# Ten probability tiles, half as wide block keys, and cross-attention scores on 32-row tiles

## The chip, the cores and the metric

The kernel runs on one core of a Trainium2 chip. The metric is the device time of one execution in microseconds. Five engines work side by side, each through a list of its own: TensorE (PE; its weight loads are shown apart, as PEld), VectorE (DVE), ScalarE (ACT), GpSimd (POOL) and SyncE (SP), which here issues the transfers. They wait for each other by semaphores only.

## What is computed

Two transformer layers over x of shape (4, 512, 256) with 16 heads of 16. Layer 0 normalizes x, attends to a context of 64 rows (192 wide, normalized too), adds the projection, and runs an MLP with an exact gelu over 1024 hidden units. Layer 1 has weights that are first rounded to 8 bits per tensor; it runs self-attention over the 512 rows, cross-attention to the raw context, and a gated MLP with a tanh gelu. In short:

```python
x = x + attend(ln1(x) @ Wq, ln2(ctx) @ Wk, ln2(ctx) @ Wv) @ Wproj + bproj
x = x + gelu(ln3(x) @ W1 + b1) @ W2 + b2
n = lnA(x)
x = x + attend(n @ q1, n @ k1, n @ v1) @ o1 + o1_b
x = x + attend(lnB(x) @ q2, ctx @ k2, ctx @ v2) @ o2 + o2_b
h, g = split(lnC(x) @ ff1 + ff1_b)
x = x + (h * gelu_tanh(g)) @ ff2 + ff2_b
```

attend is a softmax over the keys per head, with a scale of 1/4 on the scores.

## The kernel before

The four batches run as four interleaved streams. The work is cut into some 2000 tasks, such as `max:xa:0:1` of batch 2, on one engine each. `graph` (line 79) lists the tasks with an assumed cost, what they depend on, the PSUM banks that they claim or free, and what they take from a small stock; `PLACE` (line 485) gives every task a place in one common order; `order` (line 366) walks that order and gives each engine its list and each task its banks and slots. The lists are static: the program only follows them, with waits where data or a bank comes from another engine. Where the list leaves TensorE idle in the plan for over 0.59 us, `order` puts in a warm task: dummy transposes of a unit matrix into a free bank (line 1672).

A large operand is carried as a high and a low part, so most products are two or three matmuls into one bank. Attention takes three steps. A max step (`max`) multiplies queries by keys, and VectorE takes the largest score per row and head (lines 2167 and 2172). Its negative is transposed (`neg`) and enters the second product as extra rows. An exp step (`exp`) multiplies again, keys by queries, and ScalarE writes exp of it as probabilities (line 2038). A val step (`val`) multiplies these by the values; a column of ones yields the sum.

Probabilities lie in `probs`, a ring of eight tiles of 128 x 512 numbers, of which an exp fills two and a val reads four. In self-attention a unit is two exps and a val, and the graph lets an exp of unit i start when the val of unit i - 2 is done. One attention at a time holds the ring.

Cross-attention (`xa` in layer 0, `xb` in layer 1) has 64 keys only. GpSimd (line 1626) spreads the keys into `kcb`: for each half m of the heads a 128 x 256 tile in which each head's 16 rows meet only its own 64 columns, and zeros elsewhere. Four heads lie in 64 rows, so a max step is a product of 64-row tiles, two at a time, at rows 0 and 64, each into 256 columns:

```python
for n, (ql, kl) in enumerate(((0, 0), (1, 0), (0, 1))):
    for r in range(2):
        p_ = slice(64 * r, 64 * r + 64)
        mm = nc.tensor.matmul(o[:, r, i * 256:i * 256 + 256], qx[p_, ql, t * 128:t * 128 + 128],
                              kcb[b % 2][p_, m, kl, :], start=(n == 0), stop=(n == 2),
```

A task covers two of the four row blocks t of a half m: twelve matmuls into two banks, then one reduction. There are four tasks in an instance and eight instances. The exp step of cross-attention already uses four 32-row tiles (line 1816), with a part of `kcb`. ScalarE loads another table when it goes from exp to one of the gelus or back (ACT_TABLE_LOAD).

## Time and profile before

| | us |
|---|---|
| three runs, median | 632.35 |
| lowest, highest | 630.35, 633.64 |
| profiled execution, its own time | 633.86 |
| its span, first to last instruction | 632.1 |
| TensorE busy in it (95%) | 601.2 |
| VectorE busy (79%) | 496.2 |
| ScalarE busy (62%) | 394.6 |
| GpSimd busy (27%) | 169.4 |

The profile is one execution. Busy time of TensorE is time with at least one matmul under way, so tiles that work side by side count once, and the ends of matmuls are modelled. A row's "idle before" tells how long the engine had waited ahead of those instructions, and for whom.

### The profile page before, as it was taken

How to read it: one execution, taken by the hardware profiler on the slowest of the kernel's cores; microseconds unless marked ns; L12 is line 12 of the kernel's file. 1: busy time of each engine (PE TensorE's matmuls, PEld its weight loads, DVE VectorE, ACT ScalarE, POOL GpSimd, SP SyncE). 2: the span in 40 equal slices, each digit the busy share in tenths (PEclk: the TensorE clock that was granted, in tenths of full speed). 3: DMA queues.
4: the chain of work that ended last, by engine and by line, in shares of the span. 5: the costliest groups of instructions: out<-in, count | busy, mean ns of one | idle time of the engine just before them, and what ended most of it. 6: DMA issues, size and time to landing. Idle time of an engine off the chain costs nothing.

```text
span 632.1 us, 11969 instructions
## 1 busy us (share of the span) xinstructions
PE 601.2 (95%) x4394; PEld 427.1 (68%) x4394; DVE 496.2 (79%) x894; ACT 394.6 (62%) x543; POOL 169.4 (27%) x196
## 2 busy tenths in 40 slices
PE   6999899999999999999999999999999999999996
PEld 6878789788877764254434456788865535778885
DVE  6989985856679799998998876666699974676754
ACT  3764854565656648857776887655635587636542
POOL 4532628422180000027001089304000050211200
PEclk8999999999999999989999999999999889999999
DMA  7313000000381259503650000000462002000010
GB/s 246 134 30 119 8 2 1 13 1 12 122 235 29 75 143 276 149 2 124 179 105 3 4 3 3 1 1 2 150 202 52 5 2 68 2 2 1 1 34 34
DMA packets 21376, 40.68 MB, mean 64 GB/s; under 512 B 2656, under 2 KB 8448, under 8 KB 21056
## 3 DMA queue, kind: packets, MB, share of 16 engines
q1 hardware_dynamic: 21320, 39.91, 21.4%
q8 instruction: 37, 0.61, 0.4%
q14 instruction: 19, 0.16, 0.1%
HBM read 24.93 MB, written 14.97 MB: 63 GB/s over the span
## 4 chain that ended last, share of the span: by engine, by line
PE 66%; DVE 24%; issue 4%; ACT 2%; DMA 2%; POOL 1%; SPq 1%; DVEq 0%; POOLq 0%
PE banks L1654 26%; PE banks L1915 11%; DVE negmax L2167 10%; PE banks L1839 4%; PE banks L1774 3%; PE banks L1759 3%; PE banks L1801 3%; PE banks L1672 3%; DVE rowz L2134 3%; PE banks L1724 3%; PE banks L1865 2%; PE banks L1874 2%; DVE six L2123 2%; PE banks L1854 2%; PE banks L1816 1%
## 5 line engine op out<-in xcount | busy, mean ns | idle before, releaser
L2038 ACT ACTIVATE probs<-banks 128x1024 f32<-128x1024 f32 x160 | 156.2, 1026 | 40.4 <-PE banks L1801 28.1
L2167 DVE TENSOR_REDUCE negmax<-banks 128x2 f32<-128x1024 f32 x128 | 150.9, 1217 | 9.3 <-PE banks L1759 8.8
L1598 POOL TENSOR_SCALAR vareps<-meanvar 128x4 f32<-128x4 f32 x20 | 4.8, 241 | 279.4 <-DVE meanvar L2126 279.0
L1619 POOL TENSOR_TENSOR x<-x,rows 128x256 f32<-128x256 f32 x80 | 62.1, 813 | 52.4 <-DVE rowz L2134 52.4
L1839 PE MATMUL banks<-probs,vx 128*32 128x512 f32 x512 | 68.4, 612 | 0.1
L2248 DVE TENSOR_TENSOR hid_lo<-hid,hid_hi 128x512 fp32r<-128x512 f32 x64 | 45.2, 706 | 29.7 <-ACT hid_hi L2068 29.4
L1759 PE MATMUL banks<-k_stack,q_stack 48*128 48x512 f32 x256 | 54.8, 453 | 4.2 <-DVE negmax L2167 2.1
L1801 PEld LDWEIGHTS banks<-q_stack,k_stack 50*128 50x128 f32 x256 | 23.8, 184 | 51.7 <-issue 47.8
L1801 PE MATMUL banks<-q_stack,k_stack 50*128 50x512 f32 x256 | 54.8, 457 | 2.8 <-DVE negmax L2167 1.5
L2068 ACT CAST hid_hi<-hid 128x512 fp32r<-128x512 f32 x64 | 39.7, 620 | 25.6 <-DVE hid L2241 24.6
L1654 PE MATMUL banks<-hiT,wn_b 128*128 128x512 f32 x128 | 51.2, 400 | 0.6 <-DVE negmax L2167 0.6
L1654 PE MATMUL banks<-loT,wn_b 128*128 128x512 f32 x128 | 50.5, 395 | 0.0
L2172 DVE TENSOR_REDUCE negmax<-banks 128x16 f32<-128x1024 f32 x32 | 37.4, 1216 | 13.7 <-PE banks L1774 13.6
L2060 ACT ACTIVATE hid<-banks,vec 128x512 f32<-128x512 f32 x32 | 22.0, 689 | 40.5 <-PE banks L1654 40.3
L1759 PEld LDWEIGHTS banks<-k_stack,q_stack 48*128 48x128 f32 x256 | 24.0, 184 | 28.9 <-issue 25.8
L1969 ACT ACTIVATE full_t<-banks,vec 128x512 f32<-128x512 f32 x40 | 30.5, 776 | 19.6 <-PE banks L1724 19.5
L1672 PE MATMUL banks<-ident 128*128 128x128 f32 x270 | 40.0, 300 | 1.5 <-POOL ident L1586 1.5
L1672 PEld LDWEIGHTS banks<-ident 128*128 128x128 f32 x270 | 36.8, 212 | 6.2 <-issue 4.3
L2134 DVE TENSOR_SCALAR rowz<-x,meanvar,rstd 128x256 f32<-128x256 f32 x80 | 32.8, 472 | 8.6 <-POOL rstd L1601 6.9
L2063 ACT ACTIVATE hid<-banks,vec,qs 128x512 f32<-128x512 f32 x32 | 24.8, 776 | 23.5 <-PE banks L1654 23.5
L2140 DVE TENSOR_TENSOR loT<-full_t,hiT 128x512 fp32r<-128x512 f32 x40 | 31.6, 807 | 8.8 <-ACT hiT L1975 8.6
L1915 PE MATMUL banks<-w_mlp_hi,hid_hi 128*128 128x256 f32 x128 | 37.4, 292 | 0.0
(186 smaller groups left out, 1415.3 us busy)
## 6 DMA issues: line engine op xcount, KB each, us to landing
q_stack<-q_sa SPq DMA_DIRECT2D x32, 192.0 KB, 4.3
k_stack<-k_sa SPq DMA_DIRECT2D x32, 192.0 KB, 4.0
q_sa<-qx_rows SPq DMA_DIRECT2D x8, 512.0 KB, 2.8
k_sa<-k_parts SPq DMA_DIRECT2D x8, 512.0 KB, 3.3
raw1b<-in_w_dram SPq DMA_DIRECT2D x6, 512.0 KB, 5.3
x<-in_x_dram SPq DMA_DIRECT2D x4, 512.0 KB, 7.3
raw<-in_w_dram SPq DMA_DIRECT2D x2, 1024.0 KB, 9.8
raw1a<-in_w_dram SPq DMA_DIRECT2D x8, 256.0 KB, 3.0
```

Of the source, the lines that this page charges most:

```text
L1619: nc.gpsimd.tensor_tensor(xs[b][:, t, :], xs[b][:, t, :], rows[:, r, :], ALU.add).then_inc(S(f"biased{b}"), 1)
L1654: last = nc.tensor.matmul(out_, lhs, rhs, start=(i == 0), stop=(i == len(pairs) - 1))
L1672: nc.tensor.matmul(o[:, 0:128], ident[:], ident[:], start=True, stop=True)
L1759: mm = nc.tensor.matmul(o[:, par, :], q_stack[b % 2][r:r + 3 * HD, hp, t * 128:t * 128 + 128], k_stack[b % 2][r:r + 3 * HD, hp, :], start= ...
L1801: mm = nc.tensor.matmul(o[:, par, :], k_stack[b % 2][r:r + 3 * HD + 2, hp, kt * 128:kt * 128 + 128], q_stack[b % 2][r:r + 3 * HD + 2, hp, ...
L1839: mm = nc.tensor.matmul(bank(pv)[VW * j:VW * j + VW, :], vx[b % 2][:, kt, h * VS:h * VS + VW], probs[:, (first + j) % NP, :], start=(kt == ...
L1915: mm = nc.tensor.matmul(o, a_, w_, start=(m == 0 and i == 0 and t % 2 == 0), stop=(m == M - 1 and i == len(ps_) - 1), skip_group_check=True)
L2038: nc.scalar.activation(probs[:, first % NP:first % NP + 2, :], o, ACT.Exp, scale=SCALE).then_inc(release((st, b)), 1)
L2068: nc.scalar.copy(hid_hi[:, m % 2, :], hid[work(LNS[int(name[-1])][-1], b)][:, m % 2, :]).then_inc(S("hid_hi"), 1)
L2134: nc.vector.tensor_scalar(rowz[w][:, t, :], xs[b][:, t, :], meanvar[b][:, t, 0:1], rstd[b][:, t:t + 1], ALU.subtract, ALU.mult).then_inc(S ...
L2167: nc.vector.tensor_reduce(negmax[b][:, t, c:c + 3:2], o, AX.X, ALU.max, negate=True).then_inc(release((st, b)), 1)
L2248: nc.vector.tensor_tensor(hid_lo[w][:, m % 2, :], hid[w][:, m % 2, :], hid_hi[:, m % 2, :], ALU.subtract).then_inc(S("hid_lo"), 1)
```

## The change

1. `NP` goes from 8 to 10: ten tiles in the ring. In self-attention, exp 0 of unit i waits for the val of unit i - 3, and exp 1 for that of unit i - 2.
2. `kcb` halves from 256 to 128 columns: each 32-row group has two heads, so a row needs two blocks of 64. The mask that GpSimd multiplies by goes from four columns to two. This frees the room of two tiles.
3. The max step of cross-attention is one task for a half m: four 32-row tiles over all four row blocks, 48 matmuls with 128 moving columns each, into four banks that are claimed together. Two reductions of 128 x 1024 follow, as before, now one for two row groups each.
4. The exp step of cross-attention reads the narrower `kcb` whole; its matmuls keep their shapes.
5. `PLACE` is written anew, for all engines. Its numbers count in one order, 0 to 2035 before and 0 to 2019 after. Read along TensorE, the tile shape changes 283 times before and 273 times after. Read along ScalarE, exp and gelu change places ten times before and eight times after (the first exp and gelu counted).

```diff
-NP = 8
+NP = 10
...
-        return "rows64" if rest[0] == "sa" else "rows64" if name == "max" else "rows32"
+        return "rows64" if rest[0] == "sa" else "rows32" if name == "max" else "rows32"
...
-                    ([(PE, "val:sa:%d:%d" % units[i - 2], b)] if i >= 2 and jp == 0 else []),
+                    ([(PE, "val:sa:%d:%d" % units[i - 3 + jp], b)] if i >= 3 - jp else []),
...
-        ("exp:sa", 0): (617, 623, 625, 626, 720, 727, 733, 740, 743, 744, 758, 759, 768, 770, 779, 783, 786, 788,
+        ("exp:sa", 0): (685, 702, 714, 715, 721, 723, 732, 735, 742, 746, 754, 755, 756, 770, 772, 778, 780, 788,
...
-        ("mlp0", 2): (591, 594, 631, 639, 653, 665, 673, 680),
+        ("mlp0", 2): (575, 578, 588, 599, 620, 643, 658, 671),
...
-        ("down0", 2): (610, 619, 652, 664, 672, 679, 700, 701),
+        ("down0", 2): (586, 598, 619, 631, 632, 670, 682, 689),
...
-    kcb = [new(f"kcb{i}", [128, 2, 2, 4 * NK], F32R) for i in range(2)]
+    kcb = [new(f"kcb{i}", [128, 2, 2, 2 * NK], F32R) for i in range(2)]
...
-    mask = new("mask", [128, 4])
+    mask = new("mask", [128, 2])
...
                 elif name == "max":
-                    inst, m, t2 = rest[0], int(rest[1]), int(rest[2])
+                    inst, m = rest[0], int(rest[1])
                     qx = q_low[work(inst, b)][m]
                     drained(pe, (f"q:{inst}:{m}", b))
                     pe.wait_ge(S("kcb_set"), 2 * kc_count(inst, b))
-                    o = claim(pe, (st, b))
-                    for i in range(2):
-                        t = 2 * t2 + i
+                    pairs = [(f"max:{inst}:{m}:{r}", b) for r in range(2)]
+                    o = [claim(pe, key) for key in pairs]
+                    for t in range(T):
                         for n, (ql, kl) in enumerate(((0, 0), (1, 0), (0, 1))):
-                            for r in range(2):
-                                p_ = slice(64 * r, 64 * r + 64)
-                                mm = nc.tensor.matmul(o[:, r, i * 256:i * 256 + 256], qx[p_, ql, t * 128:t * 128 + 128],
+                            for g in range(4):
+                                p_, a_ = slice(32 * g, 32 * g + 32), t * 128
+                                mm = nc.tensor.matmul(o[g // 2][:, g % 2, a_:a_ + 128], qx[p_, ql, a_:a_ + 128],
                                                       kcb[b % 2][p_, m, kl, :], start=(n == 0), stop=(n == 2),
-                                                      tile_position=(64 * r, 0))
-                    mm.then_inc(done((st, b)), 1)
+                                                      tile_position=(32 * g, 0))
+                                if t == T - 1 and n == 2 and g % 2:
+                                    mm.then_inc(done(pairs[g // 2]), 1)
...
-                                p_, a_ = slice(32 * g, 32 * g + 32), g % 2 * 128
-                                nc.tensor.matmul(o[g // 2][:, g % 2, :], kcb[b % 2][p_, m, kl, a_:a_ + 128], qx[p_, ql, :],
+                                p_ = slice(32 * g, 32 * g + 32)
+                                nc.tensor.matmul(o[g // 2][:, g % 2, :], kcb[b % 2][p_, m, kl, :], qx[p_, ql, :],
...
-                    m, t2 = int(rest[1]), int(rest[2])
+                    m, r = int(rest[1]), int(rest[2])
                     o = filled(dve, (st, b))
                     nc.vector.tensor_reduce(
-                        negmax[b][:, 2 * t2:2 * t2 + 2, :].rearrange("p i (r c) -> p r i c", r=2)[:, :, :, 4 * m:4 * m + 4],
-                        o.rearrange("p r (i h k) -> p r i h k", i=2, k=NK), AX.X, ALU.max, negate=True).then_inc(
+                        negmax[b][:, :, 8 * r + 4 * m:8 * r + 4 * m + 4].rearrange("p t (i a) -> p i t a", i=2),
+                        o.rearrange("p i (t a k) -> p i t a k", t=T, k=NK), AX.X, ALU.max, negate=True).then_inc(
```

## Rows read from the trace of the kernel before

**Rows 1.** The page: busy us and share; busy tenths in 40 equal slices.
```profile
PE 601.2 (95%) x4394; PEld 427.1 (68%) x4394; DVE 496.2 (79%) x894; ACT 394.6 (62%) x543; POOL 169.4 (27%) x196
...
PE   6999899999999999999999999999999999999996
...
DVE  6989985856679799998998876666699974676754
```

**Rows 2.** The page: the chain that ended last, shares of the span by engine.
```profile
PE 66%; DVE 24%; issue 4%; ACT 2%; DMA 2%; POOL 1%; SPq 1%; DVEq 0%; POOLq 0%
```

**Rows 3.** Stages: from:to, length, busy PE PEld DVE ACT POOL (instructions), clock, DMA.
```profile
62.00:178.00 116.00, 113.51 (x897) 96.35 (x881) 84.11 (x198) 71.36 (x113) 50.38 (x52) 1.00 0.10 30
...
232.00:304.00 72.00, 67.92 (x434) 30.49 (x430) 67.21 (x110) 54.86 (x67) 16.98 (x18) 0.98 0.53 149
304.00:370.00 66.00, 63.12 (x417) 28.18 (x416) 59.33 (x81) 51.65 (x62) 6.50 (x8) 1.00 0.24 58
370.00:464.00 94.00, 91.85 (x726) 71.90 (x724) 65.28 (x127) 58.53 (x85) 38.28 (x37) 1.00 0.11 35
464.00:534.00 70.00, 65.89 (x434) 35.69 (x436) 57.67 (x79) 45.64 (x55) 8.80 (x12) 0.95 0.23 62
```

**Rows 4.** Groups by line: count | busy us, mean ns | idle before, releaser.
```profile
L1672 PE MATMUL banks<-ident 128*128 128x128 f32 x270 | 40.0, 300 | 1.5 <-POOL ident L1586 1.5
...
L1626 POOL TENSOR_TENSOR kcb<-kc,mask 128x512 fp32r<-128x512 f32 x16 | 16.6, 1058 | 20.7 <-DVE kc L2111 20.7
...
L1774 PEld LDWEIGHTS banks<-kcb,qx_rows 64*128 64x128 f32 x192 | 12.8, 186 | 2.5 <-issue 2.0 <-DVE qx_rows L2160 0.2
```

**Rows 5.** Timeline, batch 0's cross-attention scores: start us, length us, what, count.
```profile
25.73 1.43 PEld L1774 LDWEIGHTS banks<-kcb,qx_rows 64*128 64x128 f32 x24 [0.36 <-issue]
```

**Rows 6.** Timeline: full-array transposes, then loads of 32-row tiles.
```profile
30.84 1.20 PEld L1672 LDWEIGHTS banks<-ident 128*128 128x128 f32 x10
...
34.69 0.56 PEld L1816 LDWEIGHTS banks<-qx_rows,kcb 32*128 32x128 f32 x12 [0.15 <-issue]
...
35.27 0.22 PEld L1820 LDWEIGHTS banks<-negT,sel 32*128 32x128 f32 x4
```

**Rows 7.** Short stretches, columns as in rows 3: a round's start; the densest stretch.
```profile
34.71:34.74 0.03, 0.03 (x5) 0.03 (x4) 0.03 (x1) 0.03 (x2) 0.00 (x0) 1.00 0.00 0
...
61.17:62.58 1.41, 1.41 (x33) 0.72 (x37) 1.41 (x2) 0.34 (x1) 0.14 (x1) 1.00 0.00 0
```

**Rows 8.** Timeline of VectorE, batch 0's four reductions.
```profile
26.73 4.62 DVE L2172 TENSOR_REDUCE negmax<-banks 128x16 f32<-128x1024 f32 x4 [0.42 <-PE banks L1774]
```

**Rows 9.** Waits: engine and line, whom it waited for, us in total, times, longest.
```profile
ACT probs L2038 <- PE banks L1801: 28.1, 38, 3.5
...
DVE negmax L2172 <- PE banks L1774: 13.6, 7, 3.7
...
PEld banks L1839 <- ACT probs L2038: 2.7, 6, 1.0
...
ACT L2038 <- PE banks L1839: 1.0, 1, 1.0
```

**Rows 10.** Timeline of TensorE across a change of tile shape.
```profile
230.95 0.39 PE L1654 MATMUL banks<-hiT,wn_a 128*128 128x512 f32 x1
231.18 0.40 PE L1654 MATMUL banks<-loT,wn_a 128*128 128x512 f32 x1
231.51 0.73 PE L1759 MATMUL banks<-k_stack,q_stack 48*128 48x512 f32 x4
```

**Rows 11.** Timeline of ScalarE: the two table loads around batch 0's early exps.
```profile
201.97 1.28 ACT L2038 ACT_TABLE_LOAD   x1
...
207.67 1.28 ACT L2060 ACT_TABLE_LOAD   x1
```

**Rows 12.** Stages around these loads, columns as in rows 3.
```profile
204.00:212.00 8.00, 7.31 (x35) 4.54 (x34) 5.92 (x8) 7.40 (x10) 0.00 (x0) 1.00 0.00 0
212.00:220.00 8.00, 8.00 (x48) 5.98 (x47) 6.38 (x8) 2.62 (x6) 0.00 (x0) 1.00 0.49 147
```

More of the change, by code:

```diff
@@ L290, in cross_attention @@
         for m in range(F):
-            for t2 in range(2):
-                st = f"max:{inst}:{m}:{t2}"
-                add(PE, st, b, 0.72, PE_LAT, [(DVE_, f"ql:{inst}:{m}", b), (POOL_, f"ck:{inst}", b)],
-                    claim=[(st, b, 0), (st, b, 1)])
-                add(DVE_, st, b, WIDE_MAX, DVE_LAT, [(PE, st, b)], free=[(st, b, 0), (st, b, 1)])
+            both = [f"max:{inst}:{m}:{r}" for r in range(2)]
+            step = add(PE, both[0], b, 1.29, PE_LAT, [(DVE_, f"ql:{inst}:{m}", b), (POOL_, f"ck:{inst}", b)],
+                       claim=[(st, b, i) for st in both for i in range(2)])
+            for st in both:
+                add(DVE_, st, b, WIDE_MAX, DVE_LAT, [step], free=[(st, b, 0), (st, b, 1)])
         st = f"neg:{inst}"
@@ L666 @@
-        ("val:xb", 3): (1872, 1884),
+        ("ck:xa", 1): (94,),
+        ("ck:xa", 2): (140,),
+        ("ck:xa", 3): (188,),
+        ("ck:xb", 0): (345,),
+        ("ck:xb", 1): (404,),
+        ("ck:xb", 2): (1317,),
+        ("ck:xb", 3): (1371,),
+        ("ctx:xa", 0): (13,),
+        ("ctx:xa", 1): (83,),
+        ("ctx:xa", 2): (128,),
+        ("ctx:xa", 3): (162,),
+        ("ctx:xb", 0): (241,),
+        ("ctx:xb", 1): (357,),
+        ("ctx:xb", 2): (469,),
+        ("ctx:xb", 3): (1352,),
@@ L819 @@
[L819 to L821 removed]
+        ("ck:xa", 0): (36,),
+        ("ck:xa", 1): (116,),
+        ("ck:xa", 2): (149,),
+        ("ck:xa", 3): (205,),
+        ("ck:xb", 0): (348,),
+        ("ck:xb", 1): (508,),
+        ("ck:xb", 2): (1319,),
+        ("ck:xb", 3): (1372,),
+        ("ctx:xa", 0): (14,),
+        ("ctx:xa", 1): (84,),
+        ("ctx:xa", 2): (129,),
+        ("ctx:xa", 3): (169,),
+        ("ctx:xb", 0): (242,),
@@ new lines @@
+        ("q:xb", 3): (1830, 1833),
+        ("v:sa", 0): (561, 514),
+        ("v:sa", 1): (710, 891),
+        ("v:sa", 2): (1024, 1037),
+        ("v:sa", 3): (1516, 1579),
+        ("val:sa", 0): (745, 787, 831, 865),
+        ("val:sa", 1): (935, 1006, 1066, 1112),
+        ("val:sa", 2): (1176, 1238, 1288, 1295),
+        ("val:sa", 3): (1651, 1703, 1749, 1775),
+        ("val:xa", 0): (113, 115),
+        ("val:xa", 1): (186, 189),
+        ("val:xa", 2): (240, 239),
+        ("val:xa", 3): (400, 399),
@@ new lines @@
+        ("free:sa", 2): (1038,),
+        ("free:sa", 3): (1580,),
+        ("kl:sa", 0): (493, 590),
+        ("kl:sa", 1): (633, 760),
+        ("kl:sa", 2): (933, 1000),
+        ("kl:sa", 3): (1495, 1610),
+        ("kr:sa", 0): (528, 533, 591, 592),
+        ("kr:sa", 1): (694, 696, 790, 855),
+        ("kr:sa", 2): (948, 988, 1067, 1054),
+        ("kr:sa", 3): (1510, 1540, 1622, 1643),
+        ("load", 0): (7,),
+        ("load", 1): (19,),
+        ("load", 2): (39,),
+        ("load", 3): (48,),
```

918 lines of the change are left out of this document (432 added, 486 removed), and 276 rows, old and new, of the table PLACE.

## The prediction

> **What bounds the kernel now.** I read the page first. TensorE is busy 95% of the span and VectorE 79%, and the slices show that they change places: VectorE stands at 8 or 9 in the slices from 221 to 332 us (a slice is 15.8 us) and at 6 in those from 379 to 458, where TensorE is at 9 throughout [rows 1]. The chain that ended last says the same in shares: 66% on TensorE, 24% on VectorE [rows 2]. The table by stages then gives the sizes: from 62 to 178 us TensorE is busy 113.5 of 116 us, from 370 to 464 it is 91.9 of 94; from 232 to 304 VectorE is at 67.2 of 72 and TensorE at 67.9, both nearly full [rows 3]. So an edit pays where it shortens TensorE's own stream, and a shorter wait on ScalarE or GpSimd pays only in the few places where TensorE stands still. TensorE's busy time also holds 40.0 us of dummy transposes (the warm tasks, L1672), which fill idle time [rows 4]. With the 30.9 us it shows idle, some 71 us of TensorE's time computes nothing; a part of that is the start and the end (TensorE is at 6 in the first slice). That pool is what a different order can draw on.
>
> **The change part by part.**
>
> Cross-attention scores, TensorE. Before: eight instances (four batches, two layers), 48 matmuls each, two 64-row tiles side by side: 24 rounds of two. After: 96 matmuls each, four 32-row tiles side by side: 24 rounds of four, each with half the moving columns. The rounds of before are 0.113 us apart: 24 loads in 1.43 us, one load 0.186 us, so (1.43 - 0.186) / 11 for the eleven steps between twelve rounds [rows 4, 5]. Would half the columns shorten a round? Full-array transposes that move just 128 columns also come 0.11 to 0.12 us apart (10 loads in 1.20 us), so a load of 128 columns, and not the moving side, sets this step [rows 6]. Would four row groups load one after the other? Four loads of the 32-row kind take 0.22 us together against 0.186 for one, and twelve of them 0.56 us: they run side by side [rows 6]. So 192 rounds stay 192 rounds at 0.113 us: 21.7 us before and after, a change of 0. Bounds: no gain, because the load's 0.11 us stays; a loss of 9.1 us by the first rival below.
> Here a rule of the Trainium skill speaks against the change. "TensorE: Matmul & The Clock Gate", section "Back-to-back issue gap", gives a stream of load and matmul pairs some 81 ns a pair at 128 moving columns. By it 48 pairs would want 3.9 us, an estimate from that page, 2.5 more than the trace's rounds, and the sum would end near 670 us. The trace is against it where four row groups work side by side: twelve pairs of 32-row tiles are loaded in 0.56 us, 47 ns a pair, with columns four times as many [rows 6], and four loads and four matmuls are under way within 0.05 us of the first [rows 6, 7]. So the rule gets no more than the chance of rival 5.
>
> VectorE's reductions. Before, a reduction of 1024 columns could begin after 6 rounds; now both of a pair begin after 12, so the first is 6 x 0.113 = 0.68 us later. In batch 0 four reductions run back to back from 26.73 us and end the stage's wait [rows 8]: there it costs +0.68 us. VectorE waits for these scores 13.6 us over 7 times [rows 9]; most of these lie where TensorE has other work. I take two places, +1.3 us; bounds 0 and 16 x 0.68 = +10.9 us.
>
> Changes of tiling. Read along TensorE's order, the tile shape changes 283 times before and 273 times after: vals of self-attention now stand in pairs more often, and each cross-attention max is one task instead of two. One change: matmuls of one shape follow each other by 0.23 us (230.95 to 231.18), across the change by 0.33 (231.18 to 231.51), and the load that can't be drawn ahead adds some 0.1 us to the first matmul (two pairs take 0.73, where 0.23 + 0.40 would do) [rows 10]. That is 0.2 us each, 2.0 us in ten. By the chain's 66% on TensorE I count -1.3 us; bounds 0 and 10 x 0.33 = -3.3.
>
> ScalarE's tables. The exp tasks of self-attention's batch 0 stood in the middle of batch 2's first MLP; now all of that MLP's gelus come before them. Ten changes between exp and gelu become eight: the loads at 201.97 and 207.67 us go, 1.28 us each [rows 11]. ScalarE has room there (7.4 of 8 us, then 2.6 of the next 8); what TensorE lost is its idle time from 204 to 212 us, 0.69 us [rows 12]. So -0.7 us; bounds 0 and -2.6. The four exps that move behind, 4.1 us of ScalarE, land where it is at 54.9 of 72 us [rows 3]; they fit.
>
> The ring of ten. Exp 0 of a unit now waits for the val three units back instead of two. The waits it could shorten: ScalarE for a val 1.0 us once, TensorE's val for an exp 2.7 us in 6 [rows 9]. The larger wait, 28.1 us of exp for its scores on L1801, is TensorE being late and not the ring [rows 9]. I take -1.0 us; bounds 0 and -3.7.
>
> GpSimd's block keys. 16 operations of 1.06 us on 512 elements become 256 wide: between half, 0.53 us, and the same [rows 4]. That saves up to 8.5 us of an engine at 27% [rows 1] whose result lies ready before its scores are wanted in every stage but perhaps one: 0, at most -0.5. The mask's two columns fewer are nothing.
>
> The order itself. Every engine's list is written anew, and this is the part that no row prices. The large plan is unchanged, counted along the common order: when the last down product of batch 2's first MLP is issued, 28 self-attention maxes have been issued instead of 27; at the end of batch 1's self-attention 84 instead of 82; at that of batch 2 they are level. So VectorE's full stretch neither moves nor shrinks, and only small gaps differ. From the pool of 71 us I take 2%, -1.4 us, by choice. Bounds -6 and +5: the granted clock of 0.98 in one stage of 72 us and 0.95 in one of 70 [rows 3] is half speed for some 3 and 7 us, and where a new order leaves a gap such a stretch comes or goes.
>
> Sum: 0 + 1.3 - 1.3 - 0.7 - 1.0 - 1.4 = -3.1 us. The profiled execution took 633.86 us (span 632.1 and 1.8 around it): 630.8. It lies 1.5 us above the median of the three runs, 632.35, and the forecast goes by that: 629.3 us.
>
> **The rivals.**
> 1. Issue. A half's 96 instructions (48 loads, 48 matmuls) must come at 14 ns each to keep 0.113 us a round. The densest long stretch before holds 70 in 1.41 us, 20 ns each [rows 7]; nothing faster over so many is shown, though short bursts are far faster. At 20 ns a half takes 1.93 us instead of 1.36: 16 x 0.57 = +9.1 us, 638.4 us with the other terms. It decides from 16 ns on, where the gain of 3.1 us is eaten (3.1 / 16 / 96 = 2 ns). For it: that no stretch is denser. Against: that stretch was itself held up by its matmuls.
> 2. The late first reduction with its four banks at once: slower. Place: the sixteen halves of cross-attention. Price 0.68 us each, when VectorE has nothing else and TensorE waits for its result. Two are counted; five more (3.4 us) eat the gain, from ten more on it is slower by over 0.5%, and with all sixteen it is 629.3 + 14 x 0.68 = 638.8 us. For it: the 13.6 us that VectorE waits for exactly these scores [rows 9]. Against: that is 7 waits of 32, and TensorE has MLP or self-attention work beside most. The Trainium skill, "TensorEngine Tiling", section "Gotcha 1: PSUM Pressure", warns of the same: row tiles write to different banks, so that more of them are held at a time.
> 3. No net effect: the stretch from 232 to 370 us is held by VectorE's reductions of self-attention, none of which the change touches, and TensorE's saved moments turn into dummy transposes: 632 us. For it: VectorE at 67.2 of 72 us and 59.3 of 66 [rows 3]. Against: the saved tiling changes lie as well in the stretches that TensorE holds.
> 4. The new order draws more from the pool of 71 us, 8% instead of 2%: 625 us. For it: a ring that no longer ties exps to vals so closely. Against: the large plan is the same.
> 5. The change doesn't do what it says: four 32-row tiles load in turn. A round then takes 4 x 0.11 us and the kernel 192 x 0.33 = 63 us more, 693 us. The rows of the cross-attention exps exclude it but for a hundredth [rows 6].
>
> **How the numbers follow.** Forecast (626 to 631.5 us) 0.40; rival 1, 0.07; rival 2, 0.12; rival 3, 0.25; rival 4, 0.15; rival 5, 0.01. What a measurement of this kernel can tell from no change is about 0.5%, 3.2 us: 629.2 and 635.5 are the borders. Faster: rival 4 and somewhat over half of the forecast's own range, 0.39. Within: the rest of that range and most of rival 3, 0.39. Slower: rivals 1, 2 and 5 and a little of rival 3, 0.22. The range for 8 in 10 is 622 to 637 us: down to three us beyond rival 4, up into rivals 1 and 2.
>
> **What would show it.** Scores on L1774: 768 matmuls and their loads; twelve rounds of four in about 1.36 us is right, 1.9 us is rival 1, over 4 us rival 5. VectorE's wait for L1774: about 14 us is right, over 20 us with TensorE idle beside it is rival 2. Two table loads fewer on ScalarE. The busy time of the keys on L1626 near 8.5 us, not 16.6. Dummy transposes: fewer than 270 if the pool is drawn on, more if rival 3 holds. I am wrong in the main if the scores' rounds are not 0.113 us, or if the time leaves 622 to 637 because of gaps in stretches that no edit but the order touches.

## The result: slower by 7 us, and the profile after

The changed kernel takes 639.58 us (median of four runs, 638.98 to 641.52), the kernel before 632.45 us (four runs, 630.35 to 633.64). The ratio is 1.0116, 95% interval 1.0087 to 1.0145. The forecast was 629.3 us with a range of 622 to 637: wrong in sign, and outside the range. The profiled executions took 641.52 and 633.86 us, so the traces differ by 7.7 us.

The page of the changed kernel: busy time, and the chain's shares by engine.

```profile
PE 605.7 (95%) x4786; PEld 426.8 (67%) x4786; DVE 492.8 (77%) x894; ACT 391.2 (61%) x541; POOL 166.9 (26%) x196
...
PE 71%; DVE 17%; issue 4%; ACT 3%; DMA 2%; POOL 1%; SPq 1%; DVEq 0%; ACTq 0%; POOLq 0%
```

VectorE does nearly the same work as before (492.8 us against 496.2) in a longer span, and its share of the chain falls from 24% [rows 2] to 17%. The kernel did not run out of an engine: VectorE has some 11 us more in which it isn't fed. The table by stages of the changed kernel (columns as in [rows 3]; the same stretches of time, not exactly the same work) says where.

```profile
62.00:178.00 116.00, 112.86 (x930) 96.33 (x914) 83.95 (x200) 70.97 (x113) 53.53 (x57) 1.00 0.12 29
...
232.00:304.00 72.00, 65.93 (x384) 26.80 (x382) 63.58 (x97) 51.35 (x61) 10.10 (x11) 0.88 0.42 108
304.00:370.00 66.00, 62.85 (x428) 30.93 (x424) 61.88 (x92) 50.67 (x63) 11.36 (x12) 1.00 0.33 91
370.00:464.00 94.00, 91.43 (x822) 68.27 (x821) 60.26 (x121) 62.51 (x89) 50.73 (x53) 1.00 0.09 27
464.00:534.00 70.00, 66.88 (x479) 37.62 (x477) 59.79 (x84) 43.70 (x55) 4.01 (x6) 0.95 0.27 74
```

From 232 to 304 us VectorE is busy 63.6 of 72 us, where it was 67.2 [rows 3], and the granted clock of TensorE is 0.88 instead of 0.98. In no other of these stages does the clock move. VectorE has still less to do from 370 to 464 us (60.3 us after 65.3), but there TensorE is the full engine before and after, and the marks below show no loss.

To see where the time goes, I use four marks that stand in every trace: the transposes of the attention output (`out1`, sixteen matmuls in one group of the timeline). A is batch 3's in the first layer, B is batch 0's self-attention, C is batch 0's cross-attention in the second layer, D is batch 3's. The timeline of TensorE at this line, kernel before (median length, then from:to):

```profile
L1865 PE MATMUL banks<-ident,probs x16: 271/273/275, 137.7 to 139.3; 128*128 128x128 f32 x16
...
L1865 PE MATMUL banks<-ident,o_sa x16: 272/273/328, 273.7 to 276.2; 128*128 128x128 f32 x16
...
L1865 PE MATMUL banks<-ident,probs x16: 270/272/273, 393.7 to 395.8; 128*128 128x128 f32 x16
...
L1865 PE MATMUL banks<-ident,probs x16: 272/272/299, 573.8 to 575.5; 128*128 128x128 f32 x16
```

The same of the changed kernel:

```profile
L1866 PE MATMUL banks<-ident,probs x16: 271/272/273, 135.4 to 137.0; 128*128 128x128 f32 x16
...
L1866 PE MATMUL banks<-ident,o_sa x16: 272/273/328, 283.6 to 285.5; 128*128 128x128 f32 x16
...
L1866 PE MATMUL banks<-ident,probs x16: 271/272/275, 400.9 to 402.9; 128*128 128x128 f32 x16
...
L1866 PE MATMUL banks<-ident,probs x16: 272/272/273, 581.9 to 583.5; 128*128 128x128 f32 x16
```

The line numbers of the kernels differ by what each edit adds. The changed kernel is ahead by 2.3 us at A, behind by 9.9 at B, by 7.2 at C and by 8.1 at D. So nearly everything is lost between A and B, some 12 us, and part comes back. Below, each kernel is told by these four differences to the kernel before (in its profiled execution, us), by its median, and by the ratio to executions of the kernel before that were timed beside it (their medians are 631.83 to 632.93 us).

A mark stems from one execution. Runs 5 and 6 have the same lists up to A, and there they stand 3.4 us apart; their first scores start at 23.41 and 21.59 us. So a difference of some 3 us at one mark can be the execution's, the changed kernel's lead at A too. The text below goes by what is lost from one mark to the next.

| kernel | A | B | C | D | median us | ratio, 95% |
|---|---|---|---|---|---|---|
| changed kernel | -2.3 | +9.9 | +7.2 | +8.1 | 639.58 | 1.0116 (1.0087 to 1.0145) |
| 1 changed, gaps filled | -1.2 | +6.5 | +3.7 | +6.6 | 640.57 | 1.0122 (1.0084 to 1.0159) |
| 2 changed, first max later | -2.0 | +9.5 | +6.7 | +7.2 | 640.47 | 1.0105 (1.0067 to 1.0143) |
| 3 before, first max early | -0.7 | +9.2 | +9.2 | +9.2 | 642.26 | 1.0138 (1.0086 to 1.019) |
| 4 the same, no dummies there | -0.7 | +11.3 | +11.3 | +11.3 | 643.96 | 1.0172 (1.0133 to 1.0211) |
| 5 edits, old order 150 to 380 | +1.5 | +1.9 | +8.0 | +8.0 | 639.83 | 1.0119 (1.009 to 1.0147) |
| 6 edits, old order from 150 | -1.9 | -1.8 | +0.5 | +1.9 | 638.20 | 1.01 (1.0066 to 1.0134) |
| 7 edits, old order from 165 | -1.1 | +1.4 | +6.2 | +7.4 | 641.89 | 1.0148 (1.012 to 1.0176) |
| 8 before, four exps behind | -0.1 | +1.5 | +2.6 | +0.7 | 634.93 | 1.0043 (1.0023 to 1.0064) |
| 9 the same, 270 dummies | -0.2 | +1.2 | +2.0 | +1.1 | 634.44 | 1.0036 (1.002 to 1.0051) |
| 10 before, maxima forward by four | +0.8 | +6.3 | +6.5 | +4.9 | 638.79 | 1.0103 (1.0077 to 1.0128) |
| 11 the same, 270 dummies | -0.4 | +6.3 | +7.5 | +9.0 | 641.53 | 1.0148 (1.0122 to 1.0173) |
| 12 edits, old order | +3.9 | +3.8 | +8.8 | +10.0 | 643.49 | 1.0157 (1.0129 to 1.0184) |
| 13 the same, 270 dummies | +9.8 | +9.8 | +13.0 | +14.8 | 647.30 | 1.0238 (1.0212 to 1.0265) |
| 14 before, four-bank units | +4.4 | +4.3 | +8.0 | +10.4 | 644.12 | 1.0189 (1.0165 to 1.0214) |
| 15 the same, 270 dummies | +6.4 | +6.4 | +9.9 | +12.6 | 646.71 | 1.0238 (1.0205 to 1.027) |
| 16 as 14, first pair early | +4.7 | +4.5 | +6.9 | +9.3 | 643.92 | 1.02 (1.0173 to 1.0226) |
| 17 as 14, wanted pair first | +4.9 | +5.1 | +7.7 | +11.6 | 642.90 | 1.0145 (1.0119 to 1.0172) |
| 18 before, new order to 130 | -0.9 | -1.1 | -1.6 | -3.7 | 631.88 | 0.999 (0.997 to 1.0011) |

### The profile page after: what moved, and what is told of

It is laid out like the page before. It is cut to its first block, busy times and chain, and to the rows that moved or that the text cites. A ratio compares the mean times of both kernels' runs of the same rounds, so it can differ in the third digit from the quotient of the medians.

```text
span 639.7 us, 12741 instructions
## 1 busy us (share of the span) xinstructions
PE 605.7 (95%) x4786; PEld 426.8 (67%) x4786; DVE 492.8 (77%) x894; ACT 391.2 (61%) x541; POOL 166.9 (26%) x196
## 4 chain that ended last, share of the span: by engine, by line
PE 71%; DVE 17%; issue 4%; ACT 3%; DMA 2%; POOL 1%; SPq 1%; DVEq 0%; ACTq 0%; POOLq 0%
PE banks L1654 26%; PE banks L1916 12%; PE banks L1840 7%; DVE negmax L2168 6%; PE banks L1759 4%; PE banks L1802 4%; PE banks L1672 4%; PE banks L1774 3%; DVE rowz L2135 2%; PE banks L1866 2%; PE banks L1724 2%; PE banks L1855 2%; PE banks L1817 2%; PE banks L1875 2%; DVE six L2124 2%
## 5 line engine op out<-in xcount | busy, mean ns | idle before, releaser
L1619 POOL TENSOR_TENSOR x<-x,rows 128x256 f32<-128x256 f32 x80 | 64.3, 839 | 29.0 <-DVE rowz L2135 29.0
L1840 PE MATMUL banks<-probs,vx 128*32 128x512 f32 x512 | 70.6, 639 | 0.7 <-DVE negmax L2173 0.7
L1759 PE MATMUL banks<-k_stack,q_stack 48*128 48x512 f32 x256 | 56.1, 464 | 7.8 <-DMA k_stack<-k_sa 1.9
L1802 PE MATMUL banks<-q_stack,k_stack 50*128 50x512 f32 x256 | 57.3, 478 | 3.6 <-DVE negmax L2168 2.1
L1802 PEld LDWEIGHTS banks<-q_stack,k_stack 50*128 50x128 f32 x256 | 25.1, 193 | 51.5 <-issue 49.2
L2135 DVE TENSOR_SCALAR rowz<-x,meanvar,rstd 128x256 f32<-128x256 f32 x80 | 31.3, 454 | 9.9 <-POOL rstd L1601 6.4
L1916 PE MATMUL banks<-w_mlp_hi,hid_lo 128*128 128x256 f32 x128 | 36.3, 284 | 0.0
```

Of the source, the lines that this page charges most:

```text
L1619: nc.gpsimd.tensor_tensor(xs[b][:, t, :], xs[b][:, t, :], rows[:, r, :], ALU.add).then_inc(S(f"biased{b}"), 1)
L1759: mm = nc.tensor.matmul(o[:, par, :], q_stack[b % 2][r:r + 3 * HD, hp, t * 128:t * 128 + 128], k_stack[b % 2][r:r + 3 * HD, hp, :], start= ...
L1802: mm = nc.tensor.matmul(o[:, par, :], k_stack[b % 2][r:r + 3 * HD + 2, hp, kt * 128:kt * 128 + 128], q_stack[b % 2][r:r + 3 * HD + 2, hp, ...
L1840: mm = nc.tensor.matmul(bank(pv)[VW * j:VW * j + VW, :], vx[b % 2][:, kt, h * VS:h * VS + VW], probs[:, (first + j) % NP, :], start=(kt == ...
L1916: mm = nc.tensor.matmul(o, a_, w_, start=(m == 0 and i == 0 and t % 2 == 0), stop=(m == M - 1 and i == len(ps_) - 1), skip_group_check=True)
L2135: nc.vector.tensor_scalar(rowz[w][:, t, :], xs[b][:, t, :], meanvar[b][:, t, 0:1], rstd[b][:, t:t + 1], ALU.subtract, ALU.mult).then_inc(S ...
```

## The experiments

### The wait and the clock (1 to 4)

In the changed kernel TensorE's list has a max of batch 1 (`max:sa:1:2`) right behind batch 0's first val. Its keys come by a transfer that lands at 238.2 us; batch 0's exps and vals, which need nothing from it, stand behind it. The chain of waits of the changed kernel there, and behind it that of the kernel before (start, length, who):

```profile
232.24 5.95 DMA k_stack<-k_sa
...
238.29 0.79 PE banks L1759 x2
...
242.03 1.86 PE banks L1840 x8
```

```profile
242.26 0.50 PE banks L1759 x2
242.76 0.99 PE banks L1839 x8
```

Short stretches of the changed kernel around it (columns as in [rows 3]):

```profile
232.00:236.00 4.00, 4.00 (x28) 2.43 (x26) 4.00 (x5) 3.31 (x5) 0.04 (x1) 1.00 1.01 215
236.00:240.00 4.00, 2.05 (x11) 0.98 (x8) 1.67 (x4) 1.30 (x2) 0.00 (x0) 0.76 1.03 235
240.00:244.00 4.00, 4.00 (x18) 1.14 (x16) 3.86 (x5) 2.95 (x4) 0.00 (x0) 0.50 1.09 191
```

The last two of them in the kernel before:

```profile
236.00:240.00 4.00, 4.00 (x32) 1.79 (x24) 4.00 (x5) 3.64 (x5) 0.00 (x0) 1.00 1.07 222
240.00:244.00 4.00, 3.40 (x26) 1.42 (x24) 3.49 (x5) 2.79 (x5) 0.00 (x0) 1.00 0.99 389
```

After TensorE has stood idle for 1.95 us ahead of 238.29, the granted clock is 0.50, the lower level of 1.2 GHz, and a val of eight matmuls takes 1.86 us in the chain; in the chain of the kernel before, at full clock, one takes 0.99. My first theory was this clock. Run 1 keeps the order and puts dummy transposes into three gaps. A number in `FORCE` counts pairs: 14 are 28 transposes.

```diff
+        if k in FORCE:
...
+            out.append((start - 1e-6, PE, f"warm:{FORCE[k]}", len(out)))
...
+FORCE = {('pe', 'max:sa:0:0', 0): 14, ('pe', 'max:sa:1:2', 1): 17, ('pe', 'lt:b3:0', 2): 20}
```

> The changed kernel with dummy transposes put into TensorE's list at three places where it stood idle and a half-speed clock followed: 14 ahead of batch 0's first self-attention max (idle 177.5 to 179.1 us, half clock from 180.1), 17 ahead of batch 1's first (idle 236.3 to 238.3, half clock from 238.1, 251.7 and 265.4), 20 ahead of batch 2's last layer-norm transposes (idle 572.4 to 574.7, half clock from 576.0). Every other task, wait and transfer stays. Theory, gaps and then the clock: the waits themselves cost nearly what they cost before, but the clock stays at full speed behind them, so batch 0's vals take some 42 us from first to last and not 47, and the time falls to 631 to 635 us. Rival, four exps moved behind the first MLP and scores of four banks make the stage longer by themselves, and the low clock only shows that TensorE has less to do: filling changes nothing, 638 to 641 us.

640.57 us: the theory falls. The clock was held, and still B comes 6.5 us late. The stretches of run 1, and the first of them in the kernel before:

```profile
228.00:244.00 16.00, 15.34 (x113) 10.62 (x111) 11.98 (x15) 9.38 (x12) 1.06 (x1) 1.00 0.80 189
244.00:260.00 16.00, 14.54 (x102) 5.06 (x94) 15.93 (x17) 12.74 (x15) 0.00 (x0) 1.00 0.77 207
260.00:276.00 16.00, 14.14 (x93) 5.08 (x92) 15.93 (x17) 12.72 (x16) 0.00 (x0) 1.00 0.28 90
```

```profile
228.00:244.00 16.00, 15.23 (x107) 8.48 (x107) 15.49 (x17) 10.12 (x13) 1.06 (x1) 1.00 0.79 222
```

Here lies the bound of this stage. Until 244 us VectorE gets only 11.98 of 16 us, where it had 15.49, since the maxima that feed it are queued behind the wait, which the dummies fill but don't shorten; from then on it is busy 31.86 of 32 us. What it misses first it can't make up. From A to B run 1 loses 7.7 us and the changed kernel 12.2, so the filled gaps are worth 4.5 there; in the time of the whole kernel nothing of that shows, as this profile loses 2.9 us again from C to D.

Run 2 moves only that one max of the changed kernel, from place 719 to 741.5:

```diff
-        ("max:sa", 1): (808, 748, 804, 740, 783, 797, 719, 750, ...
+        ("max:sa", 1): (808, 748, 804, 740, 783, 797, 741.5, 750, ...
```

> The changed kernel with one task moved: batch 1's first self-attention max, which waited for its keys' transfer at 236.3 us with batch 0's exps and vals queued behind it, goes twelve tasks back in TensorE's list. Theory, gap and clock: the gap at 236 us and the half clock from 238 us go, the two other gaps stay: 633 to 637 us. Rival, four exps moved behind: the exps run as soon as ScalarE can, so some 1 to 2 us come back from the wait and the rest stays lost: 637 to 640 us.

640.47 us, nothing gained. The run did not take the wait away: TensorE now stands at the next max of batch 1, and B is as late. Its wait there in run 2 (who waits, for whom, us, times, longest):

```profile
PE banks L1740 <- DMA q_stack<-q_sa: 2.4, 1, 2.4
```

Runs 3 and 4 bring such a wait alone into the kernel before: its first max of batch 1 goes from place 747 to 719.5. In run 3 the planner covers a part of the wait with 44 dummy transposes (the 22 of its expectation are pairs), in run 4 not.

```diff
-        ("max:sa", 1): (754, 772, 761, 781, 797, 747, 803, ...
+        ("max:sa", 1): (754, 772, 761, 781, 797, 719.5, 803, ...
```

> The kernel before with batch 1's first self-attention max moved to the place that the changed order gives it, right behind batch 0's first val, and with 22 dummy transposes ahead of it (2.5 us). It waits there for the same transfer. Theory, gap and clock: the wait costs its own 2 to 4 us, the clock holds: 633 to 636 us. Rival, the wait alone is the loss: as much as without the transposes, 636 to 641 us.

> The same kernel, early max in the order of before, without the 22 dummy transposes, so that TensorE stands idle in the wait. Theory, gap and clock: a stretch of half clock follows within 4 us and the self-attention stage of batch 0 runs long: 637 to 642 us, at least 3 us over the filled one. Rival, the wait alone or the moved exps: within 1 us of the filled one.

642.26 and 643.96 us. One task in the wrong place costs the kernel before some 10 us, all of it before B, and none comes back. Run 3 is beyond what either side expected, and farthest from the clock's; run 4 is 1.7 us above it, between the two. The longest wait of TensorE from 226 to 250 us in run 3 and in run 4, and VectorE's in run 3:

```profile
PE banks L1740 <- DMA q_stack<-q_sa: 2.7, 1, 2.7
...
PE banks L1741 <- DMA q_stack<-q_sa: 6.8, 1, 6.8
...
241.36 1.22 DVE L2148 TENSOR_REDUCE negmax<-banks 128x2 f32<-128x1024 f32 x1 [7.00 <-PE banks L1740]
```

In run 3 the wait starves VectorE for 7 us, though dummies fill a part of it. How much of the loss is the clock's these two runs don't show: their intervals overlap, and in run 3, where 2.7 us of idle were left, the granted clock fell too, to 0.70 from 240 to 244 us (0.50 in run 4). Nor do they price the wait of the changed kernel, which was 1.95 us long and not 6.8.

### The order of one stage (5 to 11)

Read along TensorE's lists, these are batch 1's maxima ahead of each of batch 0's sixteen vals:

```
before   0 0 0 2 3 4 5 6  9  9 10 11 11 13 14 16
changed  0 1 1 3 8 8 9 9 14 14 14 14 18 18 19 20
```

The second theory: VectorE bounds the stage, so what the new order puts on it ahead of batch 0's vals makes these late. Run 5 has all edits and the new order, but from about 150 to 380 us the old order. Each task's place was set by this rule (times as planned):

```python
key = (0, new[task]) if t_new[task] < 150 else (1, old[task]) if t_old[task] < 385 else (2, new[task])
```

> All edits of the change (ring of ten, 32-row scores, half keys) and its order, except that from about 150 us to the end of batch 2's self-attention (about 380 us) all engines follow the order of the kernel before. Theory, the order of that stage: the changed kernel's lead of 2 to 3 us at 160 us is kept, batch 0's last val ends at 268 to 272 us (272.8 before, 282.4 after), what remains is the 2.5 us lost at 565 to 590 us: 630 to 634 us. Rival, the edits themselves (ring, 32-row tiles, keys) slow this stage in any order: val of batch 0 ends at 279 us or later, 637 to 641 us.

The stage answers: from A to B it loses 0.4 us where the changed kernel loses 12.2. Its marker at B:

```profile
L1847 PE MATMUL banks<-ident,o_sa x16: 272/273/328, 275.6 to 278.1; 128*128 128x128 f32 x16
```

The total doesn't: 639.83 us, 6 us lost between B and C, where the old order goes over into the new one. So I missed the total. In run 6 the old order holds to the end; run 7 does the same, but keeps the new order to 165 us.

```python
key = (0, new[task]) if t_new[task] < 150 else (1, old[task])      # run 7: 165
```

> All edits of the change; its own order up to about 150 us, the order of the kernel before from there to the end, with the cross-attention scores of the second layer in the new units. Theory, the order of the stages: as the run with the old order to 380 us, and the loss at 565 to 590 us goes too, if the new score units fit the old order: 628 to 633 us. Rival, the edits themselves: 636 to 641 us.

> As the run with the old order from 150 us on, but the new order is kept up to 165 us, behind the first cross-attention layer, so that its lead of 2.9 us there isn't given up. Theory, the stage order and then the four-bank units of the second layer are all that is lost: ahead by 2 to 3 us from 165 to 370 us, level or up to 1 us behind at the end: 631 to 635 us. Rival, the edits cost wherever they stand, as the median of the run with 150 us (638.2) would have it: 636 to 640 us.

638.20 and 641.89 us: again no loss from A to B in run 6 (0.1 us), 2.5 in run 7, which has its seam there. But both lose at the second layer's cross-attentions, B to C, 2.3 and 4.8 us. (The profiled execution of run 6, 635.74 us, is the fastest of its six, which go up to 642.27; its marks are a best case.) The theory of the stage holds; that the rest would be free of loss does not.

Runs 8 to 11 take two single pieces of the new order into the kernel before. Run 8 moves the four exps, on TensorE's list and on ScalarE's:

```diff
-        ("exp:sa", 0): (617, 623, 625, 626, 720, ...
+        ("exp:sa", 0): (690.3, 700.3, 712.3, 713.3, 720, ...
```

> The kernel before, with one thing of the new order: batch 0's first four self-attention exps come behind batch 2's last gelus (at the last two down products), not in the middle of that MLP. Theory, that stage has no room: val of batch 0 starts 2 to 3 us later, at about 235 us, the two table loads saved (at 202 and 208 us) give back 0.7, and nothing behind regains it: 633.5 to 635.5 us. Rival, the prediction's own step (they fit, the table loads go): 631 to 632.5 us.

634.93 us, the theory's 633.5 to 635.5. Run 10 moves up all of batch 1's maxima from the fifth on, on TensorE's list and on VectorE's, so that from batch 0's sixth val on three or four more of them stand ahead, 0 0 0 2 3 8 9 9 12 12 14 15 15 17 18 20:

```diff
-        ("max:sa", 1): (754, 772, 761, 781, 797, 747, 803, 793, ...
+        ("max:sa", 1): (754, 772.0, 761, 772.1, 772.3, 747, 772.4, 772.2, ...
```

> The kernel before, with one thing of the new order: four more of batch 1's self-attention maxima stand ahead of batch 0's vals, from the fifth val on (8 instead of 4 ahead of the sixth, 20 instead of 16 ahead of the last, as in the changed kernel); no task waits for a transfer that isn't there. Theory, VectorE bounds this stage: val of batch 0 ends 4 x 1.13 = 4.5 us later, and most of it stays: 635.5 to 638 us. Rival, only the wait for the transfer costs, and work moved forward comes back as soon as batch 1's vals begin: 631 to 634 us.

638.79 us, somewhat above the theory's 635.5 to 638 and far from the rival's. In both the planner had added dummies (14 and 50), which could have been the price. Runs 9 and 11 fix them at the old 270, at their old places:

```diff
-        if eng == PE and start - engine[PE] > WARM_FROM:
...
+        owed += DUMMIES.get((st, b), 0) if eng == PE else 0
+        if eng == PE and owed:
...
```

> As the run with the four exps behind, with the 270 dummy transposes of the kernel before instead of 284 (1.7 us fewer). Theory, the exps themselves cost: 633.5 to 635.5 us. Rival, the added dummies did: 631 to 633 us.

> As the run with four of batch 1's maxima forward, with the 270 dummy transposes of the kernel before instead of 320 (50 x 0.12 = 6.0 us fewer). Theory, VectorE's four maxima ahead of batch 0's vals are the cost: 636 to 640 us, val of batch 0 still 4 to 6 us later. Rival, the added dummies were: 631 to 634 us.

634.44 and 641.53 us. The marker of run 11 at B stands where it stood with the dummies (280.0 us):

```profile
L1848 PE MATMUL banks<-ident,o_sa x16: 272/272/329, 280.0 to 282.3; 128*128 128x128 f32 x16
```

So the pieces cost and the dummies don't: from A to B 1.4 us for the exps (run 9) and 6.7 for the maxima (run 11; 4 x 1.13 = 4.5 is VectorE's time alone). Their sum, 8.1, is close to the 7.7 us of run 1, but that is luck, as the place shows where they are lost. Batch 0's first val on TensorE's timeline, in the kernel before, the changed kernel, and runs 1, 9 and 11:

```profile
232.17 1.06 PE L1839 MATMUL banks<-probs,vx 128*32 128x512 f32 x8
...
235.27 1.07 PE L1840 MATMUL banks<-probs,vx 128*32 128x512 f32 x8
...
235.86 1.06 PE L1845 MATMUL banks<-probs,vx 128*32 128x512 f32 x8
...
233.62 1.06 PE L1822 MATMUL banks<-probs,vx 128*32 128x512 f32 x8
...
231.78 1.06 PE L1822 MATMUL banks<-probs,vx 128*32 128x512 f32 x8
```

Counted from A, the changed kernel loses 5.4 us ahead of this val and 6.8 behind it, run 1 4.9 and 2.8. The exps (run 9) lose 1.6 ahead of it and the maxima (run 11) all of their 6.7 behind it. The pieces don't add up either: with the 9.9 of run 3 they would make 18 us, and the changed kernel loses 12.2. So each piece alone delays B, and runs 5 and 6 show that the order of this stage is the whole loss from A to B; how the 12.2 us divide among the pieces no run shows, and what is lost ahead of the first val beyond the exps is open.

### The edits themselves (12 to 17)

Run 12: all edits, every engine in the old order, with each score unit at the place of the earlier of its two old halves.

> All edits of the change (ring of ten, 32-row scores, half keys), every engine in the order of the kernel before; only the sixteen cross-attention score tasks, which are new units of four banks, stand at the place of the earlier of their two parts. Theory: the self-attention stages from 160 to 370 us lose nothing against the kernel before (within 1.5 us), but units that take four banks at once cost 0.5 to 1 us at each of the eight cross-attentions in an order made for two: 634 to 640 us. Rival, the prediction's sum without its order term (+1.3 - 1.3 - 0.7 - 1.0): the edits alone gain or are even, 630 to 633 us.

643.49 us: the theory's side, 3.5 us above its range, and slower than the changed kernel. It loses up to A, nothing from A to B, and again up to C and D: at the cross-attentions. Which edit? Run 14 is the kernel before with its own tiles, keys, ring and order; only the two tasks of a half are one task of four banks:

```diff
-                    o = claim(pe, (st, b))
-                    for i in range(2):
-                        t = 2 * t2 + i
+                    pairs = [(f"max:{inst}:{m}:{r}", b) for r in range(2)]
+                    o = [claim(pe, key) for key in pairs]
+                    for t in range(T):
...
+                                if t == T - 1 and n == 2:
+                                    mm.then_inc(done(pairs[r]), 1)
```

> The kernel before (64-row tiles, full keys, ring of eight, its own order), with one thing of the change: the two score tasks of each cross-attention half are one task that claims all four banks before its first matmul and hands both pairs to VectorE behind its last; the matmuls are the old ones. Theory: this unit is what costs when the edits stand in the old order (643.5 us): 639 to 645 us, +4 us by 125 us, nothing from 160 to 370, the rest at the second layer's cross-attentions. Rival, the 32-row tiles, the keys or the ring cost, not the unit: 631 to 635 us.

644.12 us with nearly the same four marks: in the old order this unit alone costs what all edits cost. Runs 13 and 15 keep the 270 dummies, as the planner had added 78 and 90:

> All edits of the change in the order of the kernel before, with its 270 dummy transposes instead of 348 (78 x 0.12 = 9.4 us fewer). Theory, the four-bank units make TensorE wait: 639 to 644 us. Rival, the edits cost nothing or gain and the added dummies were the cost: 629 to 634 us, which would leave the new order as the only cause of the changed kernel's loss.

> As the run with four-bank units in the kernel before, but with the 270 dummy transposes of the kernel before at their old places; that run has 360, as the planner put 90 more where it expected TensorE to wait for four banks, 90 x 0.12 = 10.8 us. Theory, TensorE would stand idle there anyway: 639 to 645 us, idle before the scores in place of the dummies. Rival, the banks are free earlier than the planner thought, and the dummies themselves were the cost: 631 to 635 us.

647.30 and 646.71 us, more than the theory's own ranges: without the added dummies both are slower, so the dummies were not the cost. In run 15 it can be seen that TensorE waits. The second half of batch 1's scores in the first layer, on TensorE's timeline of run 15:

```profile
51.78 2.38 PE L1757 MATMUL banks<-kcb,qx_hi 64*128 64x256 f32 x24 [2.01 <-DVE negmax L2156]
```

And TensorE's waits at that line, over the whole span of run 15 (who, for whom, us in total, times, longest):

```profile
PE banks L1757 <- DVE negmax L2156: 5.0, 4, 2.0
...
PE banks L1757 <- ACT probs L2022: 3.5, 3, 1.2
```

TensorE stands idle 2.01 us, until VectorE has reduced what lies in the banks, and then runs 24 matmuls in 2.38 us, where they took 1.69 for the first half. The kernel before waits at this line for banks 0.5 us in all; run 15 waits 8.5. That is 8 of the 14 us that it loses; where the rest goes is open.

Is it the claim of four banks, or the late first reduction, which the prediction priced? VectorE's wait for these scores, 13.6 us over 7 times before [rows 9], is 27.1 over 12 in run 14, so a late reduction was possible. Run 16 hands the first pair over after half the matmuls:

```diff
-                                if t == T - 1 and n == 2:
-                                    mm.then_inc(done(pairs[r]), 1)
+                                if t % 2 == 1 and n == 2 and r == 1:
+                                    mm.then_inc(done(pairs[t // 2]), 1)
```

> As the run with four-bank units, but the first pair of banks goes to VectorE behind the first half of the matmuls, not behind the last. If the late first reduction is the price (the prediction's 0.68 us a half): most comes back, 633 to 637 us. If claiming four banks at once is (TensorE waits until four are free, and so do the tasks queued behind): 638 to 644 us, within 2 us of the run with four-bank units.

643.92 us. But in six of the sixteen halves VectorE's list takes the other pair first, so this was only a part of the test. Run 17 computes the wanted pair first everywhere:

> As the run with the early first pair, but in all sixteen halves TensorE computes first the pair that VectorE's list takes first (in six of them it was the other, so that the early release couldn't help there). If the late first reduction is a part of the price, up to 6 to 16 times 0.68 us come back: 633 to 640 us. If claiming four banks at once is the price: 641 to 645 us.

642.90 us. By the ratios, the unit costs 1.0189 - 1 or 12 us in run 14 and 9 in run 17; their intervals just overlap. (The profiled execution of 17, 645.54 us, is the slowest of its five; its marks are a worst case.) So handing the first pair over early gives back between none and some 3 us of the 12. The rest goes with the unit that claims four banks, and run 15 shows TensorE waiting for them. Two limits remain: runs 16 and 17 keep the 90 added dummies, which TensorE runs whether the four banks are free or not, and the unit also puts the second half's matmuls ahead of tasks that stood before them. Neither 16 or 17 with 270 dummies, nor two tasks of two banks at the same place, was run.

### The lead at A (18)

> The kernel before, without any edit, in the changed kernel's order up to 130 us (the first layer's cross-attentions) and its own behind that. If the lead of 2 to 3 us that the changed kernel has at 120 us is the order's: first scores of batch 0 at 21 to 23 us instead of 25.7, 629 to 631.5 us, faster than both kernels. If it is the edits' (narrower keys, one unit of scores instead of two): no lead at 120 us, 632 to 635 us.

The kernel before with the new order up to 130 us has its first scores at 21.68 us instead of 25.74 and is ahead by 0.9 us at A and 1.6 at C. The first scores are 4.1 us earlier, more than the 1.8 by which runs 5 and 6 differ there, so the order alone gives an early start; the leads at A and C lie within the scatter of a mark. As a time it is 631.88 us against 632.65, a ratio of 0.999 (0.997 to 1.0011): neither of the two expectations. No version here beats the kernel before by what can be measured.

## Why the prediction was wrong

**The step that failed is the last term of the sum: "The order itself", which "no row prices", -1.4 us by choice.** It was bounded by -6 and +5; it measured some +12 us from A to B, where the same edits in the old order lose 0.4 and 0.1 (runs 5 and 6), and the kernel ended 7 us slower. Its reason was that "the large plan is unchanged", by counts of maxima at three points: the last down product of batch 2, and the ends of two self-attentions. The counts are right, but between these points they say nothing: ahead of batch 0's fifth val the new order has 8 maxima of batch 1, the old one 3. In a stage where VectorE is busy 67.2 of 72 us [rows 3], the places of single maxima between vals are the schedule. The row that warned was in the document; I read it as "full, so it can't change" when it said "full, so any shift is paid". The prediction's last sign of being wrong came true: the time left the range by gaps in a stretch that no edit but the order touches.

**"They fit" was wrong as well.** The four exps behind were said to find room on ScalarE (54.9 of 72 us [rows 3]), and the saved table loads to give 0.7 us. The loads did go: ScalarE loads tables 8 times instead of 10. But the exps have matmuls on TensorE too, which stand ahead of the first val; there TensorE now stands idle twice, as its timeline in run 9 shows, and the val starts at 233.62 us instead of 232.17:

```profile
226.31 0.51 PE L1742 MATMUL banks<-k_stack,q_stack 48*128 48x512 f32 x2 [0.90 <-ACT negT L2005]
...
233.19 0.51 PE L1742 MATMUL banks<-k_stack,q_stack 48*128 48x512 f32 x2 [0.94 <-DVE negmax L2150]
```

Alone they cost 1.8 us (634.44 against 632.66, run 9) where -0.7 was forecast. The row of ScalarE's stage answered the wrong question: two of the four run before that stage begins, at 227.47 and 228.84 us in run 9, and the loss is TensorE's.

**No step looked past SP's queue.** In the changed kernel SP issues the transfers of batch 1's keys and queries one behind the other from 230.92 us on, and the keys that the first max needs land at 238.2. Which task of TensorE meets them first was not asked.

**The edits' own terms.** Score rounds, 0: right. A half of 48 matmuls loads in 1.42 us, the timeline of the changed kernel shows, so (1.42 - 0.187) / 11 = 0.112 us a round, as before:

```profile
376.83 1.42 PEld L1774 LDWEIGHTS banks<-kcb,qx_hi 32*128 32x128 f32 x48 [0.24 <-issue]
```

The Trainium skill's "TensorE: Matmul & The Clock Gate", section "Back-to-back issue gap", would have given some 3.9 us for these 48 pairs, an estimate from that page; the trace has 1.42, and the measurement decides. Keys, 0: no loss by them is seen, and by the median each operation fell from 1.040 to 0.614 us:

```profile
L1626 POOL TENSOR_TENSOR kcb<-kc,mask x16: 1035/1040/1142, 20.2 to 508.8; 128x512 fp32r<-128x512 f32 x16
...
L1626 POOL TENSOR_TENSOR kcb<-kc,mask x16: 607/614/1085, 18.0 to 452.3; 128x256 fp32r<-128x256 f32 x16
```

The ring, -1.0: not seen. A val's wait for an exp, 2.7 us over 6 times before [rows 9], is 7.0 over 15 in the changed kernel. In the old order ring, narrow keys and 32-row tiles together make no difference that the intervals show: 643.49 with them (run 12), 644.12 without (run 14), 647.30 and 646.71 with equal dummies. Tile-shape changes, -1.3: not tested alone. Dummy transposes: 278, where fewer than 270 would have shown the pool drawn on.

**The late first reduction, +1.3, was the wrong price of the right unit.** The unit costs 11 to 15 us in an order made for two banks (runs 12 to 15); what run 15 shows of that is that TensorE may not begin until four banks are free, 8.5 us of waits. Rival 2 names "its four banks at once" and gives 638.8 us, close to the result by number only: it priced the reduction, and it put the loss at the cross-attentions, where the changed kernel is not behind (A) or loses nothing (B to C). Its sign, a wait of VectorE for the scores of over 20 us, stands in run 14 (27.1) and not in the changed kernel (16.0). The Trainium skill's "TensorEngine Tiling (Array Packing)", section "Gotcha 1: PSUM Pressure", says that different row tiles write to different banks. No run here puts two of them into one; what the runs add is the price of claiming four banks at once.

So the two large terms hang together, by what the runs show: the unit wants another order (all edits take 643.49 to 647.30 us in the old one), the new order gives the unit room (639.58; at the score line the changed kernel waits 0.4 us at most for banks, run 15 8.5) and loses 12 us elsewhere. So the order has no price apart from the edits: with the same edits the new one ends some 4 us ahead of the old one, and loses 12 us against it from A to B. That it loses them because it makes that room no run shows. Rivals 1 and 5 are excluded by the row above; rival 3, no net effect, fails with the time; rival 4 drew on gaps, and they grew.

Open, beside the division of the 12.2 us and the two limits of runs 16 and 17: the 0.9 us that the changed kernel loses from C to D, and the 2.9 of run 1 there; and why executions of run 6 spread over 6.5 us.

## What to carry to other kernels

A rewritten static order is a term as large as the edits: don't price it by counts at the ends of a stage, but walk the in-order list through each stage that an engine fills, and ask at each task which engine it feeds, what it waits for and who is queued behind it. Price a task that claims more banks at once also by when the last of them comes free, and not only by when its first result does. Filler work that a planner adds must be held fixed before a slower time is put down to a wait; here four of five pairs were slower without the added fillers, by 1.7 to 3.8 us, so that the fillers hid a part of the loss. And pieces that are tested one by one need not add up: compare where they lose time, and not only how much.

## What the runs showed of the hardware

- Four 32-row tiles at rows 0, 32, 64 and 96 load and multiply side by side: 48 loads in 1.42 us, 0.112 us a round of four, the same as a round of two 64-row tiles [rows 5].
- After an idle stretch of 1.95 us TensorE came back at its lower level, 1.2 GHz (granted clock 0.50 from 240 to 244 us): two matmuls of a self-attention max took 0.79 us at 238.29 in the changed kernel, where the kernel before shows 0.50 (its chain, 242.26). In run 15, after 2.01 us of idle, 24 score matmuls took 2.38 instead of 1.69 us at a mean granted clock of 0.65.
- Without the dummy transposes that the planner had added, the median was higher by 1.7 us (runs 3, 4), 2.6 (14, 15), 2.7 (10, 11) and 3.8 (12, 13), and lower by 0.5 (8, 9). Only in 12 and 13 do the intervals stand apart.
- GpSimd's product of 128 x 256 numbers takes 0.614 us by the median, that of 128 x 512 took 1.040: half the elements are 0.59 of the time.
